# Expert rows, residual and row statistics of two token batches during the first max pass of attention 2: VectorE's part goes to GpSimd and ScalarE

## The chip, the cores and the metric

The program runs on one core of a Trainium2 chip: TensorE (PE, with its weight loads PEld), VectorE (DVE), ScalarE (ACT), GpSimd (POOL), SyncE (SP, which issues DMAs here) and 16 DMA engines. The metric is device time in microseconds for one execution; before the change it is 2075.04 us, the median of three runs (2073.84 to 2077.59).

## What is computed

Two layers on 2048 tokens (4 batches of 512) of width 256. Layer 0 is self-attention and a top-3 mixture of 12 experts whose output is scaled by one factor per batch. Layer 1 is attention against 4096 stored keys and values with 16 heads, and a second mixture of experts. Each of the four parts reads a layer norm of its input and is added to it:

```python
x = x + _L0_attn_ref(_layernorm(x), ...)
x = x + _L0_ffn_ref(_layernorm(x), ...)
x = x + _L1_attn_ref(_layernorm(x), ...)
x = x + _L1_ffn_ref(_layernorm(x), ...)

# the end of _L0_ffn_ref, out is the sum of a token's expert rows:
pooled = out.mean(axis=1)                                   # one mean per batch
phi = sigmoid(relu(pooled @ Wp1 + bp1) @ Wp2 + bp2)
phi_mask = (phi > 0.7).astype(out.dtype)[:, :, None]
return out * (1.0 - phi_mask * 0.8)

# _layernorm
m = jnp.mean(x, axis=axis, keepdims=True)
v = jnp.var(x, axis=axis, keepdims=True)
return (x - m) / jnp.sqrt(v + eps)
```

The seam between the second and the third part is the place of the change: for each batch the three expert rows of a token are added up, the batch's mean of the sum is taken, a factor comes out of it, the factor times the sum is added to `x`, and mean and variance of each new row of `x` are needed for the norm ahead of attention 2.

## The kernel before

**Layout.** Tokens lie on partitions: `x`, `acc` are 128 partitions x 16 tiles x 256 columns; batch c owns the tiles 4c to 4c+3 (TB is 4, NB is 4, D is 256, S is 512). `acc` holds the bias part of the expert output, `expert_sums[c]` the three rows per token that were scattered to memory and are loaded back by `load_sums` (three DMAs of 512 KB for a batch; batch 2's lie in the buffer `pring`, batch 3's in `last_rows`).

**Blocks.** The program is a row of blocks. Each engine has its own list of instructions in a block, in the order in which the code issues them, and all five meet at a block's end. There is no scheduler: the order is that of the code, and semaphores (`wait_ge`, `then_inc`) tie the engines.

**The block of the change** starts after the experts and ends where the rows of softmax maxima of the first attention stage are loaded. It finishes batches 0 and 1 first, one after the other. Then comes a loop over NH = 32 max units (`for u in range(NH)`, in the list of `pe` and in that of `dve`): in each, TensorE multiplies keys by queries into two banks of PSUM (`max_unit`, line 1117), and VectorE takes the maximum of each row over them (`max_reduce`, line 1123). The units alternate between two pairs of banks, so TensorE may be up to two units ahead of VectorE. Tables keyed by u hang further work between the units:

- `PIECE` (TensorE): the four transposes of batch 1's normed tiles (`turn_tile`, line 180), then the four pieces of batch 1's query projection (`query_piece`, line 1207). ScalarE copies what they give (lines 175, 1217, 1220), GpSimd splits off the low half (`leave`, line 1225).
- `ADD` (VectorE): at u = 4 `add_rows(2)` adds batch 2's expert rows to `acc` (lines 1405 and 1411). Batch 3's are added by GpSimd at line 1296.
- `POOLED` (TensorE): per tile of batches 2 and 3 two products with a column of ones (`pool_tokens`, line 1310), 8 tiles in all, at u = 5 to 8 and 14 to 17. `TAKE_POOLED` (VectorE) scales the result out of PSUM.
- `FAC_HIDDEN`, `FAC_SUMMED` (TensorE) and `FACTOR` (VectorE): the factor of batches 2 and 3 in small steps.
- `RESIDUAL` (VectorE): at u = 28 and 30 `residual(c)` (line 1449: x = acc * factor + x over 128x1024) and `stats_of(c)` (lines 1456, 1459, 1461).

After the last unit VectorE makes a row of maxima out of the parts (lines 1133 to 1147), SyncE stores it and loads it back in another layout (`store_maxima`, `load_maxima`), and the block ends. SyncE's list in this block also loads what the next block needs: after `leave(1, 0)` the stored queries of batch 1 (`load_queries`), then the values (`load_values`, line 1071). All of it must have landed at the block's end.

**The next block** is attention 2: 32 stages of 16 steps, in which TensorE makes scores (line 1697), ScalarE exponentials, TensorE products with the values (line 1712), and VectorE the max units of the following stage. Its first work are six max units that nothing else accompanies.

```python
POOLED = {u0 + i: (c, i) for c, u0 in ((2, 5), (3, 14)) for i in range(TB)}
ADD = {4: 2}
FACTOR = {20: 1, 21: 2, 23: 3, 24: 4, 25: 5, 26: 6, 27: 7}
RESIDUAL = {28: 2, 30: 3}
...
for u in range(NH):
    if u in ADD:
        add_rows(ADD[u])
...
    dve.wait_ge(max_mm, u + 1)
    max_reduce(first_unit(u), 0, 4 + 2 * (u % 2)).then_inc(max_taken, 1)
```

## Time and profile before

| | us |
|---|---|
| median of three runs | 2075.04 |
| lowest, highest | 2073.84, 2077.59 |
| the profiled execution, its own time | 2070.49 |
| its span, first to last instruction | 2068.8 |
| PE busy | 1925.2 (93%) |
| DVE busy | 1558.7 (75%) |
| ACT busy | 1343.4 (65%) |
| POOL busy | 331.4 (16%) |

The busy shares are means over the whole program. In most of it, the attention stages, TensorE is busy without a break; in the block of the change another engine is, so the block has to be looked at by itself: the page's 40 slices show PE at 4, 6 and 9 tenths in the tenth to twelfth slice (465 to 620 us) and at 9 from there on. The profiled execution is 4.55 us below the median, and the 1.69 us between its time and its span lie outside the traced instructions.

### The profile page before, as it was taken

How to read it: one execution, taken by the hardware profiler on the slowest of the kernel's cores; microseconds unless marked ns; L12 is line 12 of the kernel's file. 1: busy time of each engine (PE TensorE's matmuls, PEld its weight loads, DVE VectorE, ACT ScalarE, POOL GpSimd, SP SyncE). 2: the span in 40 equal slices, each digit the busy share in tenths (PEclk: the TensorE clock that was granted, in tenths of full speed). 3: DMA queues.
4: the chain of work that ended last, by engine and by line, in shares of the span. 5: the costliest groups of instructions: out<-in, count | busy, mean ns of one | idle time of the engine just before them, and what ended most of it. 6: DMA issues, size and time to landing. Idle time of an engine off the chain costs nothing. (4 is left out here: it accounts for less than half of the span.)

```text
span 2068.8 us, 40386 instructions
## 1 busy us (share of the span) xinstructions
PE 1925.2 (93%) x15912; PEld 979.8 (47%) x15912; DVE 1558.7 (75%) x2055; ACT 1343.4 (65%) x2648; POOL 331.4 (16%) x331
## 2 busy tenths in 40 slices
PE   8948999984699999999999999999999999998997
PEld 5647899972333333333333333333333333356675
DVE  4564122216889999999999999999999999932555
ACT  3203444430067888888888888888888888874322
POOL 0004344422010100000000000000000000011573
PEclk9968999995579999999999999999999999999998
DMA  4315678848421322112221102222103000011135
GB/s 151 97 64 166 205 254 262 250 139 191 49 19 25 64 54 25 23 26 24 33 39 22 21 22 31 31 36 27 20 12 92 9 10 9 9 37 39 52 102 168
DMA packets 168433, 150.45 MB, mean 73 GB/s; under 512 B 89610, under 2 KB 136694, under 8 KB 167478
## 3 DMA queue, kind: packets, MB, share of 16 engines
q1 hardware_dynamic: 158838, 122.16, 25.4%
q0 software_dynamic: 9408, 25.70, 3.9%
q8 instruction: 128, 2.10, 0.4%
q14 instruction: 59, 0.48, 0.1%
HBM read 108.30 MB, written 32.37 MB: 68 GB/s over the span
## 5 line engine op out<-in xcount | busy, mean ns | idle before, releaser
L1123 DVE TENSOR_REDUCE maxp<-banks 128x2 f32<-128x1024 f32 x1024 | 1236.7, 1221 | 34.9 <-PE banks L1117 34.7
L1832 ACT ACTIVATE pring<-banks 128x512 f32<-128x512 f32 x2048 | 1110.7, 597 | 198.5 <-PE banks L1697 77.4
L1712 PE MATMUL banks<-pring,vcur 128*17 128x256 f32 x8192 | 642.3, 387 | 9.0 <-ACT osb L1826 8.1
L1697 PE MATMUL banks<-qst,kst 50*128 50x512 f32 x2048 | 512.0, 497 | 0.0
L1117 PE MATMUL banks<-kst,qst 50*128 50x512 f32 x2048 | 421.7, 409 | 40.7 <-DVE maxp L1123 18.3
L1697 PEld LDWEIGHTS banks<-qst,kst 50*128 50x128 f32 x2048 | 192.4, 184 | 430.6 <-ACT pring L1832 409.4
L1712 PEld LDWEIGHTS banks<-pring,vcur 128*17 128x17 f32 x8192 | 138.8, 95 | 380.6 <-issue 193.1
L843 ACT ACTIVATE hT<-banks,b 128x128 f32<-128x128 f32 x295 | 107.8, 367 | 187.8 <-PE banks L779 172.9
L1117 PEld LDWEIGHTS banks<-kst,qst 50*128 50x128 f32 x2048 | 198.0, 190 | 62.3 <-DVE maxp L1123 38.3
L981 DVE TENSOR_SCALAR yo<-banks,wblock 128x256 f32<-128x256 f32 x59 | 28.6, 484 | 224.8 <-PE banks L788 224.8
L1669 POOL TENSOR_TENSOR osb<-osb,pairs 64x512 f32<-64x512 f32 x31 | 39.5, 1274 | 724.8 <-DMA pairs<-osb 724.8
L779 PE MATMUL banks<-xgT,w1r 128*128 128x128 f32 x1180 | 143.3, 277 | 1.0 <-issue 1.0
L779 PEld LDWEIGHTS banks<-xgT,w1r 128*128 128x128 f32 x1180 | 138.0, 193 | 1.8 <-issue 1.4
L788 PE MATMUL banks<-w2all,hT 128*128 x590 | 137.8, 381 | 0.0
L788 PEld LDWEIGHTS banks<-w2all,hT 128*128 128x128 f32 x590 | 107.6, 190 | 15.0 <-issue 2.7
L1674 POOL TENSOR_TENSOR osb<-osb,pairs 64x512 f32<-64x512 f32 x31 | 39.6, 1277 | 436.9 <-DMA pairs<-reciprocals 436.9
L732 POOL DMA_INDIRECT expert_rows<-yo,target_i x59 | 61.3, 1038 | 157.0 <-DVE yo L981 152.0
L2175 PE MATMUL banks<-wgu,xgT 128*128 x156 | 52.6, 459 | 0.0
L2423 DVE COPY xgT<-banks 128x256 f32<-128x256 f32 x39 | 16.6, 425 | 37.9 <-PE banks L2188 37.9
L175 ACT COPY xnT<-banks 128x512 f32<-128x512 f32 x12 | 6.4, 589 | 55.1 <-PE banks L180 55.1
L2093 POOL DMA_INDIRECT expert_rows<-yo,target_i x39 | 38.5, 987 | 19.7 <-ACT yo L2281 11.4
L2218 PE MATMUL banks<-wd,hT 88*128 x156 | 40.3, 380 | 1.2 <-DVE hT L2439 1.2
(335 smaller groups left out, 1245.1 us busy)
## 6 DMA issues: line engine op xcount, KB each, us to landing
w1r<-in_L_ffn_w SPq DMA_DIRECT2D x59, 640.0 KB
kst<-key_parts SPq DMA_DIRECT2D x18, 512.0 KB
key_parts<-ksp SPq DMA_DIRECT2D x32, 256.0 KB, 3.1
w2all<-in_L_ffn_w SPq DMA_DIRECT2D x12, 640.0 KB, 7.9
qst<-query_parts SPq DMA_DIRECT2D x90, 64.0 KB
kf<-in_kT SPq DMA_DIRECT2D x16, 256.0 KB, 5.6
vcur<-in_v SPq DMA_DIRECT2D x16, 256.0 KB, 9.0
yb<-expert_rows SPq DMA_DIRECT2D x8, 512.0 KB, 5.5
```

What stands on the lines that cost most here:

```text
L732: nc.gpsimd.indirect_dma_start(placed, bass.IndirectOffsetOnAxis(ap=target_i[:, b:b + 1], axis=0), yo[b % YO][:], None).then_inc(y_out[b % ...
L779: mm = nc.tensor.matmul(ps[:, HB + n % HR, 0:P], w1r[b % W1R][:, k, i * P:(i + 1) * P], xgT[b % 2][:, k, :], start=(k == 0), stop=(k == KD ...
L788: mm = nc.tensor.matmul(ps[:, YB + b % 2, 0:D], hT[b % 2][:, i, :], w2all[:, bass.ds(e, 1), i, :].rearrange("p o d -> p (o d)"), start=(i ...
L843: nc.scalar.activation(hT[b % 2][:, i, :], ps[:, HB + n % HR, 0:P], ACT.Relu, bias=b1[:, bass.ds(e * NI + i, 1)]).then_inc(h_taken, 1)
L1117: mm = nc.tensor.matmul(ps[:, base + r, :], qst[i][rows, hp, qt * P:(qt + 1) * P], keys[rows, hp, kb * 512:(kb + 1) * 512], start=True, st ...
L1123: return nc.vector.tensor_reduce(maxp[:, :, hp, qt, kb], ps[:, base:base + 2, :], X, ALU.max)
L1674: nc.gpsimd.tensor_tensor(osb[0:2 * VR], osb[0:2 * VR], bc[:], ALU.mult).then_inc(out_done, 1)
L1697: nc.tensor.matmul(ps[:, score_bank(n), :], kst[g % 2][rows, h, kt * P:(kt + 1) * P], qst[i][rows, h, :], start=True, stop=True).then_inc( ...
L1712: mm = nc.tensor.matmul(ps[VR * j:VR * j + VC, 7, cols], vcur[g % 2][:, 2 * m + j // 2, 2 * h + j % 2, :], pring[:, (G % 2) * HG + j, cols ...
L1832: nc.scalar.activation(pring[:, n % (2 * HG), :], ps[:, score_bank(n), :], ACT.Exp, scale=float(DH) ** -0.5).then_inc(exp_done, 1)
L2175: mm = nc.tensor.matmul(ps[:, bank, 0:2 * H1], xgT[b % 2][:, k, :], wgu[:, k, bass.ds(experts[b], 1)].rearrange("p o g h -> p (o g h)"), s ...
L2218: mm = nc.tensor.matmul(ps[:, 5 + u % 2, 0:D], hT[u % 2][0:HC, c, :], wd[:, bass.ds(e, 1), c, :].rearrange("p o d -> p (o d)"), start=(c = ...
```

## The change

VectorE's list loses the additions of batch 2, the residual and the statistics of both batches and the first steps of the factor. GpSimd adds the rows of batch 2, then of batch 3, and folds each sum of four tiles to one (two additions more, into the first row of the batch's `expert_sums`), so that TensorE needs two products per batch instead of eight. ScalarE takes the mean out of PSUM, makes the factor's first steps, scales `acc` by the factor, and, after GpSimd has added it to `x`, sums each row of `x` (an activation with an accumulated output), and sums its squared distance from the mean. The last four steps of the factor stay on VectorE, at u = 22 to 25. The tables change, the four transposes come at u = 1 to 4 and the query pieces at u = 6 to 9. The number of bytes that the DMAs move is the same.

```diff
-                ADD = {4: 2}
-                POOLED = {u0 + i: (c, i) for c, u0 in ((2, 5), (3, 14)) for i in range(TB)}
-                POOLED_BANK = {2: 2, 3: 0}
-                TAKE_POOLED = {9: 2, 18: 3}
-                FAC_HIDDEN, FAC_SUMMED = 19, 21
-                FACTOR = {20: 1, 21: 2, 23: 3, 24: 4, 25: 5, 26: 6, 27: 7}
-                RESIDUAL = {28: 2, 30: 3}
-                PIECE = {u0 + i if i < TB else u1 + i - TB: (b, i) for b, u0, u1 in ((1, 5, 10),) for i in range(TB + KD * KD)}
+                POOLED = {10: 2, 18: 3}
+                FAC_HIDDEN, FAC_SUMMED = 20, 21
+                FACTOR = {22: 4, 23: 5, 24: 6, 25: 7}
+                PIECE = {u0 + i if i < TB else u1 + i - TB: (b, i) for b, u0, u1 in ((1, 1, 6),) for i in range(TB + KD * KD)}
...
-                        tiles = slice(TB * 3, TB * 4)
-                        pool.wait_ge(erows_in[3], 16 * TOP0)
...
+                        for n, c in enumerate((2, 3)):
+                            pool.wait_ge(erows_in[c], 16 * TOP0)
+                            for k in range(TOP0):
+                                if k:
+                                    pool.wait_ge(pool_add, TOP0 * n + k)
+                                nc.gpsimd.tensor_tensor(tiles_of(acc, c), tiles_of(acc, c), expert_sums[c][:, k], ALU.add).then_inc(pool_add, 1)
+                            pool.wait_ge(pool_add, TOP0 * (n + 1))
+                            nc.gpsimd.tensor_tensor(expert_sums[c][:, 0, 0:2], acc[:, TB * c:TB * c + 2, :], acc[:, TB * c + 2:TB * c + 4, :],
+                                                    ALU.add).then_inc(rows_folded, 1)
+                            pool.wait_ge(rows_folded, n + 1)
+                            nc.gpsimd.tensor_tensor(folded_rows(c), expert_sums[c][:, 0, 0], expert_sums[c][:, 0, 1], ALU.add
+                                                    ).then_inc(rows_added, 1)
                         for m in range(KD):
                             leave(pool, 1, m)
+                        for n, c in enumerate((2, 3)):
+                            pool.wait_ge(scaled, n + 1)
+                            nc.gpsimd.tensor_tensor(tiles_of(x, c), tiles_of(x, c), tiles_of(acc, c), ALU.add).then_inc(x_added, 1)
...
+                        def pool_folded(c):
+
+                            pe.wait_ge(rows_added, c - 1)
...
+                            for m in range(KD):
+                                mm = nc.tensor.matmul(ps[:, m, c:c + 1], folded_rows(c)[:, m * P:(m + 1) * P], ones[:, 0:1],
+                                                      start=True, stop=True)
+                            mm.then_inc(pooled_mm, 1)
...
                         take_queries(act, 1)
+                        last = slice(2, NB)
+                        for c in (2, 3):
+                            act.wait_ge(pooled_mm, c + 1)
+                            nc.scalar.activation(pooled[:, :, c:c + 1], ps[:, 0:KD, c:c + 1], ACT.Copy, scale=1.0 / S).then_inc(pooled_done, 1)
...
                         exp_of(2, 2, NB)
+                        act.wait_ge(fac_done, 3)
+                        for c in (2, 3):
+                            nc.scalar.activation(tiles_of(acc, c), tiles_of(acc, c), ACT.Copy, scale=fac[:, c:c + 1]).then_inc(scaled, 1)
+                        for n, c in enumerate((2, 3)):
+                            four = slice(TB * n, TB * (n + 1))
+                            act.wait_ge(x_added, n + 1)
+                            for t in range(TB):
+                                nc.scalar.activation(unread(c, t), x[:, TB * c + t, :], ACT.Copy,
+                                                     accum_out=row_sum[:, TB * n + t:TB * n + t + 1]).then_inc(row_sums, 1)
+                            act.wait_ge(row_sums, TB * (n + 1))
+                            nc.scalar.mul(minus_mean[:, four], row_sum[:, four], -1.0 / D).then_inc(means, 1)
+                            nc.scalar.mul(meanvar[:, TB * c:TB * (c + 1), 0], row_sum[:, four], 1.0 / D)
+                            act.wait_ge(means, n + 1)
+                            for t in range(TB):
+                                nc.scalar.activation(unread(c, t), x[:, TB * c + t, :], ACT.Square, bias=minus_mean[:, TB * n + t:TB * n + t + 1],
+                                                     accum_out=square_sum[:, TB * n + t:TB * n + t + 1]).then_inc(squares, 1)
...
-                            if u in ADD:
-                                add_rows(ADD[u])
...
-                            if u in RESIDUAL:
-                                residual(RESIDUAL[u], 2)
-                                stats_of(RESIDUAL[u])
```

The order of the instructions shows what becomes of each engine's list. First VectorE in the loop of the max units, before the change, from its first reduce to the factor's second step (line 1405 and 1411 are the additions, 1486 takes the pooled mean, 1422 is a step of the factor):

```order
L1123 TENSOR_REDUCE maxp<-banks 128x2 x4
L1405 TENSOR_TENSOR acc<-acc,pring 128x1024 x2
L1411 TENSOR_TENSOR acc<-acc,pring 128x256 x4
L1123 TENSOR_REDUCE maxp<-banks 128x2 x5
L1486 TENSOR_SCALAR pooled<-banks 128x2
L1123 TENSOR_REDUCE maxp<-banks 128x2 x9
L1486 TENSOR_SCALAR pooled<-banks 128x2
L1123 TENSOR_REDUCE maxp<-banks 128x2 x2
L1422 TENSOR_SCALAR hp<-banks,bp 128x2
```

And VectorE's whole loop in the change (the last row is the first step after the loop):

```order
L1123 TENSOR_REDUCE maxp<-banks 128x2 x22
L1477 TENSOR_SCALAR ephi<-ephi 128x2
L1123 TENSOR_REDUCE maxp<-banks 128x2
L1480 RECIPROCAL phi<-ephi 128x2
L1123 TENSOR_REDUCE maxp<-banks 128x2
L1483 TENSOR_SCALAR fac<-phi 128x2
L1123 TENSOR_REDUCE maxp<-banks 128x2
L1486 TENSOR_SCALAR fac<-fac 128x2
L1123 TENSOR_REDUCE maxp<-banks 128x2 x7
L1133 TENSOR_REDUCE mneg<-maxp 128x8
```

Twenty-two reduces now stand in a row, and between the last steps and the end there is nothing but reduces; the two additions, the residual and the statistics are gone. GpSimd in the same block, with the lines that go and those that come:

```order
-L1296 TENSOR_TENSOR acc<-acc,last_rows 128x1024 x3
-L1225 TENSOR_TENSOR qsp<-qf,qsp 128x512 x2
-L1240 UNCONDITIONAL_BRANCH
-L1660 UNCONDITIONAL_BRANCH
+L1304 TENSOR_TENSOR acc<-acc,pring 128x1024 x3
+L1306 TENSOR_TENSOR pring<-acc 128x512
+L1309 TENSOR_TENSOR pring<-pring 128x256
+L1304 TENSOR_TENSOR acc<-acc,last_rows 128x1024 x3
+L1306 TENSOR_TENSOR last_rows<-acc 128x512
+L1309 TENSOR_TENSOR last_rows<-last_rows 128x256
+L1233 TENSOR_TENSOR qsp<-qf,qsp 128x512 x2
+L1315 TENSOR_TENSOR x<-x,acc 128x1024 x2
```

The two instructions of `leave` (now line 1233) stand behind ten additions instead of three, and the last two are new behind them. ScalarE's list from the pooled means to the first batch's variance, all of it new but the exponential (line 1397, `ephi`):

```order
+L1411 ACTIVATE pooled<-banks 128x2 x2
+L1413 ACTIVATE hp<-banks,bp 128x2
+L1415 ACTIVATE gp<-hp,wp 128x2
+L1417 ACTIVATE phi<-banks,bp 128x2
+L1397 ACTIVATE ephi<-phi 128x2
+L1421 ACTIVATE acc<-acc,fac 128x1024 x2
+L1426 ACTIVATE pring,row_sum<-x 128x256 x4
+L1429 ACTIVATE minus_mean<-row_sum 128x4
+L1430 ACTIVATE meanvar<-row_sum 128x4
+L1433 ACTIVATE pring,square_sum<-x,minus_mean 128x256 x4
+L1436 ACTIVATE vareps<-square_sum 128x4
```

The last five rows come once more for batch 3, with `last_rows` in the place of `pring`; they are the last thing that ScalarE does in the block.

## Rows read from the trace of the kernel before

**Rows 1.** Windows, the loop of max units to the block's end: busy us (x instructions).

```profile
504.20:570.65 66.45, 37.91 (x118) 19.09 (x118) 55.31 (x71) 3.42 (x7) 9.88 (x5) 0.55 0.47 88
```

**Rows 2.** Timeline, VectorE and GpSimd: start, length, instruction, [idle before <- releaser].

```profile
505.07 4.62 DVE L1123 TENSOR_REDUCE maxp<-banks 128x2 f32<-128x1024 f32 x4 [7.55 <-PE banks L1117]
...
509.60 2.47 DVE L1405 TENSOR_TENSOR acc<-acc,pring 128x1024 f32<-128x1024 f32 x2
...
512.11 7.87 DVE L1411 TENSOR_TENSOR acc<-acc,pring 128x256 f32<-128x256 f32 x4
512.20 7.50 POOL L1296 TENSOR_TENSOR acc<-acc,last_rows 128x1024 f32<-128x1024 f32 x3 [8.63 <-DMA last_rows<-expert_rows]
```

**Rows 3.** Timeline, VectorE's residual of batch 2, the reduces behind it, the last ones.

```profile
554.37 1.27 DVE L1449 SCALAR_TENSOR_TENSOR x<-acc,fac,x 128x1024 f32<-128x1024 f32 x1
...
557.61 2.35 DVE L1123 TENSOR_REDUCE maxp<-banks 128x2 f32<-128x1024 f32 x2
...
563.11 2.35 DVE L1123 TENSOR_REDUCE maxp<-banks 128x2 f32<-128x1024 f32 x2
```

**Rows 4.** Timeline, the start of the next block, TensorE and VectorE.

```profile
570.71 1.22 PE L1117 MATMUL banks<-kst,qst 50*128 50x512 f32 x4 [9.90 <-PEq L1240]
571.54 11.41 DVE L1123 TENSOR_REDUCE maxp<-banks 128x2 f32<-128x1024 f32 x10 [5.17 <-PE banks L1117]
```

**Rows 5.** Timeline, TensorE: a pooled tile, a transpose, max units around query pieces.

```profile
521.90 1.01 PE L1310 MATMUL banks<-ones,acc 128*128 128x1 f32 x4
...
522.77 0.67 PE L180 MATMUL banks<-ident,xn 128*128 128x128 f32 x2
...
527.23 0.80 PE L1117 MATMUL banks<-kst,qst 50*128 50x512 f32 x2
...
529.96 0.79 PE L1117 MATMUL banks<-kst,qst 50*128 50x512 f32 x2
...
533.63 0.50 PE L1117 MATMUL banks<-kst,qst 50*128 50x512 f32 x2
...
535.12 0.83 PE L1117 MATMUL banks<-kst,qst 50*128 50x512 f32 x4
```

**Rows 6.** Timeline, a GpSimd instruction with two inputs beside a reduce.

```profile
533.60 1.27 POOL L1225 TENSOR_TENSOR qsp<-qf,qsp 128x512 fp32r<-128x512 f32 x1 [13.90 <-ACT qf L1220]
...
534.17 1.23 DVE L1123 TENSOR_REDUCE maxp<-banks 128x2 f32<-128x1024 f32 x1 [0.25 <-PE banks L1117]
```

**Rows 7.** Groups by form: GpSimd's additions; VectorE's for batches 0 and 1: busy, mean ns.

```profile
L1296 POOL TENSOR_TENSOR acc<-acc,last_rows 128x1024 f32<-128x1024 f32 x3 | 7.3, 2449 | 8.8 <-DMA last_rows<-expert_rows 8.6
...
L1411 DVE TENSOR_TENSOR acc<-acc,kst 128x256 f32<-128x256 f32 x8 | 2.9, 420 | 0.1
```

**Rows 8.** Groups by form, ScalarE: with a bias tile, with an accumulated output, a plain copy.

```profile
L843 ACT ACTIVATE hT<-banks,b 128x128 f32<-128x128 f32 x295 | 107.8, 367 | 187.8 <-PE banks L779 172.9
...
L2281 ACT COPY yo<-banks 128x256 f32<-128x256 f32 x39 | 14.5, 372 | 29.1 <-PE banks L2218 29.1
...
L537 ACT ACTIVATE pm<-banks,nmax 128x512 f32<-128x512 f32 x16 | 11.0, 687 | 25.5 <-DVE nmax L586 25.5
...
L537 ACT ACTIVATION_READ_ACCUMULATOR pm<-banks,nmax 128x1 f32 x16 | 3.1, 193 | 0.0
```

**Rows 9.** Tile `pring`: its loads and their landing; timeline: the store behind `leave`.

```profile
L1203 SPq DMA_DIRECT2D pring<-expert_rows x3: 507/507/585, 493.0 to 494.2; - x3
...
DMA to landing us min/median/max: 11.2/11.9/13.1
...
534.95 0.36 SPq L1237 DMA_DIRECT2D query_parts<-qsp  x1
```

**Rows 10.** Windows of 5 us: after PE busy come PEld, DVE, ACT, POOL, PEclk, DMA share.

```profile
560.00:565.00 5.00, 0.80 (x2) 0.29 (x2) 4.90 (x12) 0.00 (x0) 0.00 (x0) 0.50 0.00 0
...
585.00:590.00 5.00, 5.00 (x28) 1.45 (x26) 2.46 (x3) 2.42 (x5) 0.00 (x0) 0.50 0.01 3
...
605.00:610.00 5.00, 5.00 (x52) 1.72 (x48) 5.00 (x5) 4.44 (x9) 0.00 (x0) 1.00 0.00 0
```

More of the change, by code:

```diff
@@ L1186, in build @@
                 FEW = KEYS // 4
[L1187 to L1194 removed]
+                POOLED = {10: 2, 18: 3}
+                FAC_HIDDEN, FAC_SUMMED = 20, 21
+                FACTOR = {22: 4, 23: 5, 24: 6, 25: 7}
+                PIECE = {u0 + i if i < TB else u1 + i - TB: (b, i) for b, u0, u1 in ((1, 1, 6),) for i in range(TB + KD * KD)}
+                rows_folded, hidden_taken, scaled, x_added, row_sums, means, squares = l1_sems(
+                    "rows_folded hidden_taken scaled x_added row_sums means squares")
+                row_sum, minus_mean, square_sum = (sb(n, [P, 2 * TB], F32, qs) for n in ("row_sum", "minus_mean", "square_sum"))
                 def first_unit(n):
@@ L1204, in load_sums, with tiles_of, folded_rows, unread @@
                                      ).then_inc(erows_in[c] if c else first_in[k], 16)
+                def tiles_of(t, c):
+                    return t[:, TB * c:TB * (c + 1), :]
+                def folded_rows(c):
+                    return expert_sums[c][:, 1, 0]
+                def unread(c, t):
+                    return expert_sums[c][:, 2, t]
                 def query_piece(m, k):
@@ L1290, in _ @@
                         apply_of(pool, 1)
-                        tiles = slice(TB * 3, TB * 4)
-                        pool.wait_ge(erows_in[3], 16 * TOP0)
-                        for k in range(TOP0):
-                            if k:
-                                pool.wait_ge(pool_add, k)
-                            w = nc.gpsimd.tensor_tensor(acc[:, tiles, :], acc[:, tiles, :], expert_sums[3][:, k], ALU.add)
-                            w.then_inc(pool_add if k < TOP0 - 1 else rows_added, 1)
+                        for n, c in enumerate((2, 3)):
[10 more added lines that the diff above has]
+                                                    ).then_inc(rows_added, 1)
@@ L1350, in _ @@
                                         pe.wait_ge(main.taken, KD * (b + 1))
-                                        pe.wait_ge(pooled_done, 3)
+                                        pe.wait_ge(q_left, KD * b)
                                     query_piece((i - TB) // KD, (i - TB) % KD)
@@ L1390, in _ @@
                         take_queries(act, 1)
-                        exp_of(2, 2, NB)
+                        last = slice(2, NB)
+                        for c in (2, 3):
+                            act.wait_ge(pooled_mm, c + 1)
+                            nc.scalar.activation(pooled[:, :, c:c + 1], ps[:, 0:KD, c:c + 1], ACT.Copy, scale=1.0 / S).then_inc(pooled_done, 1)
+                        act.wait_ge(phi_mm, 2 * 2 + 1)
+                        nc.scalar.activation(hp[:, last], ps[:, 0, 8:10], ACT.Relu, bias=bp1[:, 0:1]).then_inc(hidden_taken, 1)
@@ new lines, in _ @@
+                        act.wait_ge(hidden_taken, 1)
+                        nc.scalar.activation(gp[:, last], hp[:, last], ACT.Copy, scale=wp2[:, 0:1]).then_inc(gp_done, 1)
+                        act.wait_ge(phi_mm, 2 * 2 + 2)
+                        nc.scalar.activation(phi[:, last], ps[:, 0, 16:18], ACT.Identity, bias=bp2[:, 0:1]).then_inc(phi_done, 1)
+                        exp_of(2, 2, NB)
+                        act.wait_ge(fac_done, 3)
+                        for c in (2, 3):
+                            nc.scalar.activation(tiles_of(acc, c), tiles_of(acc, c), ACT.Copy, scale=fac[:, c:c + 1]).then_inc(scaled, 1)
@@ new lines, in _ @@
+                        for n, c in enumerate((2, 3)):
[11 more added lines that the diff above has]
+                                                     accum_out=square_sum[:, TB * n + t:TB * n + t + 1]).then_inc(squares, 1)
+                            act.wait_ge(squares, TB * (n + 1))
+                            nc.scalar.activation(vareps[:, TB * c:TB * (c + 1)], square_sum[:, four], ACT.Copy, scale=1.0 / D,
+                                                 bias=EPS).then_inc(main.var_done, 1)
@@ L1538, in build @@
             EARLY = 6
+            ON_VECTOR = 2
             plan = schedule()
@@ L1916, in front_results @@
                                 wait_unit(dve, units)
-                                norm_stats(dve, NB + b, rows, main)
+                                norm_stats(dve, ON_VECTOR + b, rows, main)
                                 dve.wait_ge(main.rstd_done, NB + b + 1)
```

24 lines of the change are left out of this document (6 added, 18 removed).

## The prediction

> **What bounds the kernel now.** The chain of waits, followed back from the last instruction, reaches only to the second mixture of experts, so it says nothing of this place. I went by the views of one stretch instead: first the windows, to see which engine fills the stretch from the first max unit to the block's end; then the timeline of that engine, to see what it does; then the groups by form, for prices.
>
> In the stretch of 66.45 us VectorE is busy for 55.31, TensorE for 37.91, GpSimd for 9.88 and ScalarE for 3.42 [rows 1]. VectorE is the bound here, and two engines are nearly free. VectorE's reduces begin at 505.07 [rows 2], and the last ends at 563.11 + 2.35 = 565.46 [rows 3], so its line is 60.39 us long. Where nothing hinders them ten reduces take 11.41 us [rows 4], 1.141 each, so 32 need 36.5. The additions of batch 2 take 2.47 + 7.87 = 10.34 [rows 2]; the reader should see that the four narrow ones take 7.87 beside GpSimd's additions, 1.97 each, where the same form takes 0.420 elsewhere [rows 7]. From the residual to the next reduce it is 557.61 - 554.37 = 3.24 [rows 3], and there are two of these, 6.48. That leaves 60.39 - 36.5 - 10.34 - 6.48 = 7.1 for small steps and for waits on TensorE. From the last reduce to the next block it is 570.71 - 565.46 = 5.25 [rows 3, 4]: the row of maxima goes to memory and back.
>
> **VectorE's line after the change.** The 16.8 us of additions, residuals and statistics go. Of the 7.1 us of waits, a part goes and a part comes:
> - Four units with transposes. TensorE needs 0.80 + 0.67 for such a unit [rows 5] against VectorE's 1.141, so at most 0.33 each, 1.3 in all. TensorE may run ahead of VectorE, and I take 0.7.
> - Four units with query pieces. A unit takes 529.96 - 527.23 = 2.73 at TensorE's lower clock and 535.12 - 533.63 = 1.49 at the higher [rows 5]; the max unit itself, 0.80 and 0.50 long, tells which is which. In this execution the four took 535.12 - 527.23 = 7.89, 3.3 over VectorE's pace. All at the lower clock would be 6.4 over it, all at the higher 1.4. Now they come after less work of TensorE than before, so more of them may run slowly: I take 4.8.
> - Two folded tiles instead of eight pooled ones. A tile costs 1.01 beside a unit's 0.80 [rows 5], so at most 0.67 each, 1.3 for two; I take 0.6.
> - Four small steps of the factor, and at u = 22 the wait for ScalarE. From unit 20 on there are two products (1.01 as above), two short activations, one product and two more activations, each activation no dearer than the 0.367 of a wider one [rows 8]. That is 2.5 to 3.0 us beside two reduces, 2.3. Between 0 and 0.9 with the steps; I take 0.6.
>
> The sum of these is 6.7, between 1.4 and 9.9. VectorE's line is then 36.5 + 6.7 = 43.2 us and ends at 548.3, and with the unchanged 5.25 behind it the maxima have landed at 553.5.
>
> **ScalarE's line.** It now ends with work that nothing follows in the block. The factor is ready seven reduces before VectorE's end, at 548.3 - 8.0 = 540.3. ScalarE scales 128x1024: no row has it. From 0.367 for 128 columns and 0.687 for 512 [rows 8] a column costs 0.83 ns, and 1024 come to 1.11. GpSimd adds it to x, 2.45 [rows 7]. Two handovers at 0.1 (three additions of 2.449 fill 7.50 us [rows 2, 7], 0.08 a gap). So ScalarE starts on batch 2 at 544.1. Per batch there are four plain activations of 256 columns, 0.372, four with a bias tile, 0.367 + 128 x 0.83 ns = 0.474, and eight readings of the accumulator, 0.193 [rows 8]. Three small ones come to 0.26 each (0.367 less 128 columns). With 0.24 for three waits on its own results a batch takes 5.95 if the readings add up fully, and 4.15 if all but the last of a row of four lie beside the next activation. I take the middle, 5.05, as no row shows such activations back to back: 10.1 for both. Batch 3's x is ready at 546.5, ahead of need. ScalarE ends at 554.2, between 552.4 and 556.0. That is 0.7 behind the maxima, so ScalarE ends the block by a little: the two lines are nearly even.
>
> **What stays hidden.** GpSimd has been free since 503.57 (8.63 idle before 512.20 [rows 2]), and batch 2's rows have landed at 494.2 + 13.1 = 507.3 at the latest [rows 9]. A batch takes 7.50 for the additions, 1.27 for the wide fold [rows 6] and 0.68 for the narrow (by the 2.3 ns a column that 1.27 and 2.449 give), with gaps 9.6. So the folds are ready at 516.9 and 526.5. TensorE asks for the first after unit 10, near 505.07 + 11.4 + 5.5 = 522.0, and for the second after unit 18, near 531.4. Both have about 5 us to spare; past that, TensorE stands there, the units queued behind it stand, and VectorE with them. Behind the additions stands `leave`: its first half is done at 527.8 instead of 534.95 [rows 9], so SyncE's loads come 7.1 us earlier. Before, the DMA queues are empty from 560 on [rows 10], 25.1 us after that store; now that is 552.9 at the latest, just ahead of ScalarE. Seven more semaphores are cleared once after attention, for which no row has a price; against bounds of microseconds I count nothing.
>
> **The sum.** The block ends at 554.2 instead of 570.71, 16.5 us sooner, and nothing behind it knows when it began: the next block starts from a meeting of all engines, and TensorE is busy without a break from there on [rows 10]. The profiled execution would take 2070.49 - 16.5 = 2054.0. It stood 4.55 below the median, and I forecast from the median: 2075.04 - 16.5 = **2058.5 us**. Bounds: VectorE's line may be 5.3 shorter or 3.2 longer (1.4 and 9.9 for 6.7), and behind it the end comes 0.7 sooner if the maxima are last, or 1.9 later by ScalarE's upper price: 2052.5 to 2063.6 if all falls on one side.
>
> **Rivals.**
> 1. *VectorE's reduces are held up by GpSimd.* GpSimd now works beside reduces for 2 x 9.5 + 2 x 2.45 = 23.8 us. The narrow additions of rows 2 show what such a hold-up looks like: 1.97 instead of 0.420. If every reduce had to stand while a GpSimd instruction runs, VectorE would be 23.8 us longer: 2082.3, slower than before. It decides once more than 16.5 of the 23.8 are lost. Against it: a GpSimd instruction with two inputs kept 1.27 and the reduce beside it 1.23 [rows 6]; a reduce reads PSUM, not two tiles of SBUF as those additions do. The Trainium skill (SBUF — State Buffer, "SBUF: two separate sides") has GpSimd and VectorE lock a shared pair of ports for a whole instruction, and on VectorE's side only where two inputs lie in SBUF or a two-port mode runs; by that rule, with which both rows agree, the 23.8 cost nothing. 0.05.
> 2. *GpSimd's line becomes the bound.* If each of its ten instructions had to wait for a running reduce, up to 1.2 us apiece, the second fold would be 12 us later, 7.1 beyond its slack: 2065.6. Against it rows 6 again, and that the forecast leaves 5 us. The Trainium skill (GPSIMD Engine Reference, "Engine selection") speaks against the move as such: elementwise additions belong on VectorE, GpSimd being about twice as slow with two inputs. The rows agree on the price, 2.449 against 2.47 for two [rows 2, 7]; but that rule turns into time only in this rival, where GpSimd ends last. 0.06.
> 3. *TensorE's clock.* The next block begins at the lower of its two levels, 1.2 GHz (granted 0.50), at which 28 matmuls start in 5 us; at 2.4 GHz it is 52 [rows 10]. Each microsecond longer at the lower level costs 1 - 28/52 = 0.46. The rise came between 590 and 605 [rows 10], 20 to 34 us into the block. What TensorE does in the loop is now denser in one place and shorter in all, so it may come 10 us sooner or later: 2053.9 or 2063.1. 0.07 and 0.10.
> 4. *The loads end the block.* If values and queries land no sooner than they did, the end is near 560 and the time 2064.3. Against it the earlier `leave`. 0.05.
> 5. *It saves nothing,* since a wait that I don't see takes up what VectorE gives: 0.03. That the change doesn't do what it says is excluded by the order: the additions and residuals are gone from VectorE's list, and ScalarE's has no table load among the new rows.
>
> **How the numbers follow.** The forecast, with its bounds, gets 0.64. Faster are it and rivals 2, 3 and 4: 0.92. A measurement of this kernel can tell some 0.2% from no change, 4.1 us; within it lies rival 5, 0.03, and beyond it on the other side rival 1, 0.05. The range goes from rival 3's sooner rise to rival 2, 2053.5 to 2065.5, and leaves out rivals 1 and 5 and the outermost part of the bounds, where all of them fall on one side.
>
> **What would show it.** In the profile after: 22 reduces with no other VectorE instruction among them; the reduces still at 1.14 to 1.22 beside GpSimd's additions (rival 1 if not); TensorE's two fold products without a wait for GpSimd (rival 2 if not); the last reduce near 548; ScalarE's last activation near 554 and the next block's first matmul right behind it. If that matmul waits for a DMA, or comes later than 557, the sum is wrong; if it comes near 554 and the time is not 12 to 21 us lower, rival 3 has to carry the difference.

## The result, and the profile after

The changed kernel takes **2054.19 us**, the median of four runs (2048.88 to 2056.56), against 2074.44 (2073.69 to 2077.59) for the kernel before in runs beside it. The ratio is 0.9895 with a 95% interval of 0.9878 to 0.9912. Of the 2075.04 us shown ahead of the prediction that is 21.8 us, between 18.3 and 25.3. The profiled execution took 2053.05 us with a span of 2051.3.

The windows of the changed kernel follow: the loop of max units to the block's end, which answers to [rows 1], and then three stretches of 5 us in the next block, which answer to the last two of [rows 10]. The columns are those of rows 1 and rows 10.

```profile
504.67:553.09 48.42, 34.05 (x94) 14.22 (x94) 38.26 (x40) 15.11 (x52) 25.30 (x15) 0.57 0.65 121
...
565.00:570.00 5.00, 5.00 (x28) 1.73 (x28) 2.81 (x3) 2.17 (x4) 0.00 (x0) 0.50 0.06 4
570.00:575.00 5.00, 5.00 (x48) 1.64 (x48) 4.30 (x4) 4.14 (x8) 0.00 (x0) 0.91 0.02 5
575.00:580.00 5.00, 4.89 (x50) 1.72 (x48) 5.00 (x5) 4.46 (x9) 0.00 (x0) 1.00 0.00 0
```

VectorE's busy time fell from 55.31 to 38.26, ScalarE's rose from 3.42 to 15.11 and GpSimd's from 9.88 to 25.30. The stretch is 18 us shorter. TensorE's granted clock in the next block is 0.50, its lower level, from 565 to 570, and 0.91 in the mean of the 5 us after.

The timeline of the changed kernel over the same stretch, VectorE, GpSimd, ScalarE, SyncE's queue and the TensorE rows that matter (start, length, instruction, idle time before it and what ended that):

```profile
505.53 7.73 DVE L1123 TENSOR_REDUCE maxp<-banks 128x2 f32<-128x1024 f32 x6 [6.85 <-PE banks L1117]
...
507.70 7.23 POOL L1304 TENSOR_TENSOR acc<-acc,pring 128x1024 f32<-128x1024 f32 x3 [2.96 <-DMA pring<-expert_rows]
...
514.41 1.23 DVE L1123 TENSOR_REDUCE maxp<-banks 128x2 f32<-128x1024 f32 x1 [1.15 <-PE banks L1117]
...
516.35 0.73 POOL L1309 TENSOR_TENSOR pring<-pring 128x256 f32<-128x256 f32 x1
...
516.84 1.23 DVE L1123 TENSOR_REDUCE maxp<-banks 128x2 f32<-128x1024 f32 x1 [1.20 <-PE banks L1117]
...
517.05 7.22 POOL L1304 TENSOR_TENSOR acc<-acc,last_rows 128x1024 f32<-128x1024 f32 x3
...
518.32 1.23 DVE L1123 TENSOR_REDUCE maxp<-banks 128x2 f32<-128x1024 f32 x1 [0.25 <-PE banks L1117]
...
519.80 11.41 DVE L1123 TENSOR_REDUCE maxp<-banks 128x2 f32<-128x1024 f32 x10 [0.25 <-PE banks L1117]
...
520.03 0.61 PE L1327 MATMUL banks<-ones,pring 128*128 128x1 f32 x4
...
525.70 0.73 POOL L1309 TENSOR_TENSOR last_rows<-last_rows 128x256 f32<-128x256 f32 x1
...
529.72 1.01 PE L1327 MATMUL banks<-ones,last_rows 128*128 128x1 f32 x4
...
535.95 9.70 SPq L1071 DMA_DIRECT2D vcur<-in_v  x4
...
538.56 0.16 DVE L1486 TENSOR_SCALAR fac<-fac 128x2 f32<-128x2 f32 x1
538.62 8.01 DVE L1123 TENSOR_REDUCE maxp<-banks 128x2 f32<-128x1024 f32 x7
...
538.75 2.19 ACT L1421 ACTIVATE acc<-acc,fac 128x1024 f32<-128x1024 f32 x2 [3.96 <-DVE fac L1486]
...
539.98 4.67 POOL L1315 TENSOR_TENSOR x<-x,acc 128x1024 f32<-128x1024 f32 x2 [11.09 <-ACT acc L1421]
...
542.37 0.42 ACT L1426 ACTIVATE pring<-x 128x256 f32<-128x256 f32 x1 [1.43 <-POOL x L1315]
542.69 0.19 ACT L1426 ACTIVATION_READ_ACCUMULATOR pring<-x 128x1 f32 x1
542.78 0.40 ACT L1426 ACTIVATE pring<-x 128x256 f32<-128x256 f32 x1
543.09 0.19 ACT L1426 ACTIVATION_READ_ACCUMULATOR pring<-x 128x1 f32 x1
543.18 0.40 ACT L1426 ACTIVATE pring<-x 128x256 f32<-128x256 f32 x1
...
547.57 1.11 SPq L1099 DMA_DIRECT2D maxima<-mrows  x1
...
550.62 0.20 ACT L1436 ACTIVATE vareps<-square_sum 128x4 f32<-128x4 f32 x1
550.87 0.58 SPq L1106 DMA_DIRECT2D qst<-maxima  x2
...
553.12 1.22 PE L1117 MATMUL banks<-kst,qst 50*128 50x512 f32 x4 [7.91 <-PEq L1248]
```

Five things are to be read here.

- **VectorE's line** goes from 505.53 to 538.62 + 8.01 = 546.63, so it is 41.10 us long instead of 60.39: 19.29 shorter.
- **The reduces beside GpSimd's additions** keep their length: ten fill 11.41 us, 1.141 each, while GpSimd adds from 517.05 to 524.27. Four of the narrow additions took 7.87 in such a place [rows 2].
- **TensorE does not wait for the folds.** The first is ready at 516.35 + 0.73 = 517.08 and is used at 520.03, the second at 526.43 and 529.72: 2.95 and 3.29 us to spare.
- **ScalarE is not last.** From 542.37 to 550.62 + 0.20 = 550.82 it does both batches in 8.45 us, and the next block begins 2.3 us later. Each reading of the accumulator starts 0.09 before its activation ends, and the next activation 0.10 before the reading ends, so a row of them goes at 0.40 apiece. Two activations without a reading between them overlap as well, by 0.09 (the two of 128x1024 are 1.14 us long each and take 2.19 together), so a reading of 0.19 adds about 0.1 to a row. The Trainium skill (ScalarE: Activation LUTs, "What ACT_TABLE_LOAD costs") says that activations back to back overlap by some 93 ns; the trace agrees, 0.09 for the two of 128x1024, and shows as much on either side of a reading.
- **The end is the maxima's trip.** From the store of the maxima to their reload is 550.87 - 547.57 = 3.30 us of SyncE's time. From the last reduce to the next block's first matmul it is 553.12 - 546.63 = 6.49, where it was 5.25.

From the first reduce to the next block's first matmul it is 47.59 us instead of 65.64. The block is **18.05 us shorter**.

The DMA view of the changed kernel, 545 to 554 us in 40 slices of 0.225 us, says why the trip is longer. Each digit is the busy share of the 16 DMA engines in tenths:

```profile
DMA  9999999799999999999932100000000100000000
```

They are full until about 549.5 and drain by 550.4: the loads of the values, issued from 535.95 on, are still running when the maxima are to go to memory. Before, the share was 0.00 from 560 to 565 [rows 10], and store and reload came behind that, 2.02 us apart:

```profile
566.40 0.61 SPq L1099 DMA_DIRECT2D maxima<-mrows  x1
...
568.42 0.58 SPq L1106 DMA_DIRECT2D qst<-maxima  x2
```

### The profile page after: what moved, and what is told of

Read it like the earlier page. It is cut to its first block and busy times, and to the rows that moved or that the text cites. A ratio compares the mean times of both kernels' runs of the same rounds, so it can differ in the third digit from the quotient of the medians.

```text
span 2051.3 us, 40368 instructions
## 1 busy us (share of the span) xinstructions
PE 1920.6 (94%) x15888; PEld 976.5 (48%) x15888; DVE 1541.8 (75%) x2024; ACT 1355.7 (66%) x2693; POOL 347.4 (17%) x340
## 5 line engine op out<-in xcount | busy, mean ns | idle before, releaser
L2460 DVE COPY xgT<-banks 128x256 f32<-128x256 f32 x39 | 16.6, 425 | 38.0 <-PE banks L2225 38.0
L2124 POOL DMA_INDIRECT xg<-normed_rows,source_i x39 | 38.6, 991 | 12.2 <-issue 10.1
```

## The experiments

Four numbers are read from each trace: the **block**, from the first reduce to the next block's first matmul; **VectorE's line**, from the first reduce to the last one's end; the **trip**, from there to that matmul; and the **clock's rise**, from that matmul to the first attention product shorter than 0.8 us, which tells that TensorE runs at its higher level (eight of these products take 1.05 us where the granted clock is 0.50, and 0.63 where it is 1.00). Where something else than the trip ended the block, its column is empty. A time with a ratio is a median of several runs set against runs of the kernel before beside it; the other times are single executions. Block, line, trip and rise are read from one execution each.

| kernel | time, us | ratio (95%) | block | line | trip | rise |
|---|---|---|---|---|---|---|
| before, profiled | 2070.49 | | 65.64 | 60.39 | 5.25 | 23.1 |
| e0_before_again | 2075.24 | | 65.66 | 60.48 | 5.18 | 16.7 |
| e0_before_third | 2077.13 | | 66.55 | 61.44 | 5.11 | 18.7 |
| changed | 2054.19 | 0.9895 (0.9878 to 0.9912) | 47.59 | 41.10 | 6.49 | 18.7 |
| e1_again | 2054.54 | 0.9905 (0.9886 to 0.9925) | 47.66 | 40.62 | 7.04 | 20.9 |
| e1_third | 2055.68 | | 47.98 | 40.87 | 7.11 | 21.0 |
| e2_residual_back | 2056.74 | 0.9922 (0.9896 to 0.9948) | 52.59 | 47.46 | 5.13 | 16.6 |
| e3_adds_apart | 2067.05 | 0.9968 (0.9955 to 0.9982) | 59.21 | 54.02 | 5.19 | 16.6 |
| e4_values_early | 2050.65 | 0.9887 (0.9866 to 0.9908) | 45.78 | 40.75 | 5.03 | 23.1 |
| e6_scalar_longer | 2057.24 | | 50.10 | 40.90 | | 18.9 |
| e7_adds_on_vector | 2057.69 | | 50.49 | 45.39 | 5.10 | 18.9 |
| e8_tensor_kept_busy | 2055.62 | 0.9922 (0.9905 to 0.9939) | 49.73 | 41.90 | | 14.6 |
| e9_tiles_not_folds | 2061.27 | | 52.95 | 46.19 | | 21.0 |

**Both kernels again** (e1_again and e1_third the changed one, e0_before_again and e0_before_third the one before; no edit).

> The changed kernel, unaltered, once more, to get its time against the kernel before from more runs. Its profile showed the block of the change 18.0 us shorter, the first attention stage another 2 us shorter because TensorE's clock rose 17.5 us into it instead of 22.2, and 2 us given back later. Theory A (the saving is the block's, VectorE's line plus the way of the maxima through memory): 17 to 20 us less than before, and the mean granted clock of a run tells its place in the spread. Rival B (something outside the block gains too, a fixed amount): 21 us or more in the median.

> The kernel before, unaltered, one more profile, to see which of its lengths repeat. Theory A: the block is 66.5 us again to 0.3. Rival B or the clock: the first attention stage's part at the lower clock, 22.2 us in the first profile and 14 to 21 in five profiles of shorter blocks, is chance from run to run and comes out anywhere in that range; if it is 22 again, the shorter block lets the clock rise sooner.

> The kernel before, a third profile. The block 66 us again; from the next block's start to the first attention product at the higher clock it was 23.1 and 16.7 us: chance, so anywhere from 14 to 24.

> The changed kernel, a third profile. The block 48 us again; from the next block's start to the first attention product at the higher clock it was 18.7 and 20.9 us: chance, so anywhere from 14 to 24. If the changed kernel lies well below the one before in three against three, the shorter block does bring the clock up sooner.

The block repeats to within 0.4 us in the changed kernel and 0.9 in the one before, and the three pairs give 18.0 to 18.6 us between them. A difference of less than about a microsecond between two rows of the table is therefore not told apart from such scatter. The rise of the clock does not repeat: 23.1, 16.7 and 18.7 us before, 18.7, 20.9 and 21.0 after. The two sets overlap, so no effect of the change on the clock is to be seen in them. Over the six and 17 runs beside e1_again the medians lie 17.4 us apart, the means 19.2, which is what theory A of e1_again expected and not the 21 or more of its rival.

**VectorE's residual and statistics put back** (e2_residual_back): batches 2 and 3 get their residual and statistics on VectorE, in units 28 and 30 as before; GpSimd's last two additions and ScalarE's scaling and statistics go. GpSimd's row additions and the folds stay.

```diff
                 FACTOR = {22: 4, 23: 5, 24: 6, 25: 7}
+                RESIDUAL = {28: 2, 30: 3}
...
-                            nc.gpsimd.tensor_tensor(tiles_of(x, c), tiles_of(x, c), tiles_of(acc, c), ALU.add).then_inc(x_added, 1)
...
+                            if u in RESIDUAL:
+                                residual(RESIDUAL[u], 2)
+                                stats_of(RESIDUAL[u])
```

> The changed kernel with the residual and the row statistics of batches 2 and 3 put back on VectorE at units 28 and 30, as before the change; additions and folds stay on GpSimd. Theory A (VectorE's line is the bound): the block is 6.5 us longer than in the changed kernel, about 54.9 instead of 48.4, the time 10 to 13 us below before. Rival C (ScalarE's line ends the block or nearly so, so that taking its tail away gives something back): less than 5 us longer.

The timeline of that kernel, VectorE's two residuals with the reduces behind them, and the next block's first matmul:

```profile
542.41 1.28 DVE L1474 SCALAR_TENSOR_TENSOR x<-acc,fac,x 128x1024 f32<-128x1024 f32 x1
...
545.65 2.35 DVE L1123 TENSOR_REDUCE maxp<-banks 128x2 f32<-128x1024 f32 x2
...
547.92 1.27 DVE L1474 SCALAR_TENSOR_TENSOR x<-acc,fac,x 128x1024 f32<-128x1024 f32 x1
...
551.16 2.35 DVE L1123 TENSOR_REDUCE maxp<-banks 128x2 f32<-128x1024 f32 x2
...
558.64 0.79 PE L1117 MATMUL banks<-kst,qst 50*128 50x512 f32 x2 [9.78 <-PEq L1249]
```

A residual with its statistics takes 545.65 - 542.41 = 3.24, as before [rows 3], and the line is 47.46 - 41.10 = 6.36 us longer. The block is only 5.0 longer, where 6.5 were expected, since the trip falls back to 5.13: the store of the maxima comes 6.9 us later, and its reload follows after 2.02 us, as in the kernel before. So the move of residual and statistics is worth 6.4 us on VectorE, of which the later end of the line hides 1.4.

**GpSimd's additions held back in the kernel before** (e3_adds_apart): the kernel before, in which GpSimd waits for VectorE's last narrow addition.

```diff
                         pool.wait_ge(erows_in[3], 16 * TOP0)
+                        pool.wait_ge(erows_done, 3 * TB)
```

> The kernel before with one wait more: GpSimd starts its three additions for batch 3 only after VectorE has finished those of batch 2. Nothing is moved. Theory D (of the 10.3 us that the additions of batch 2 took, 6.2 were VectorE standing while GpSimd held what both need): the four narrow additions take 0.42 each instead of 1.97, VectorE's line is 5 to 6 us shorter, and so is the block. Rival: they stay near 2 us each, or TensorE's waits take up what is won: 0 to 2 us.

Its timeline, VectorE's additions of batch 2 and GpSimd's first one of batch 3:

```profile
508.83 2.47 DVE L1406 TENSOR_TENSOR acc<-acc,pring 128x1024 f32<-128x1024 f32 x2
...
511.33 1.43 DVE L1412 TENSOR_TENSOR acc<-acc,pring 128x256 f32<-128x256 f32 x4
...
512.91 2.34 POOL L1297 TENSOR_TENSOR acc<-acc,last_rows 128x1024 f32<-128x1024 f32 x1 [10.03 <-DVE acc L1412]
```

The four narrow additions take 1.43 instead of 7.87 [rows 2], VectorE's line is 60.39 - 54.02 = 6.37 us shorter, and the ratio of 0.9968 is 6.6 us of 2071.95. GpSimd starts 512.91 - 504.29 = 8.62 us behind the first reduce instead of 512.20 - 505.07 = 7.13, so 1.5 later. So 6.4 of the 10.34 us that the prediction counted as "additions" were VectorE standing while GpSimd's additions of 2.45 us ran beside them. The trace of the kernel before shows it one by one, VectorE's second to fourth narrow addition and GpSimd's three:

```profile
512.20 2.54 POOL L1296 TENSOR_TENSOR acc<-acc,last_rows 128x1024 f32<-128x1024 f32 x1 [8.63 <-DMA last_rows<-expert_rows]
...
512.45 2.57 DVE L1411 TENSOR_TENSOR acc<-acc,pring 128x256 f32<-128x256 f32 x1
...
514.82 2.40 POOL L1296 TENSOR_TENSOR acc<-acc,last_rows 128x1024 f32<-128x1024 f32 x1
...
514.95 2.55 DVE L1411 TENSOR_TENSOR acc<-acc,pring 128x256 f32<-128x256 f32 x1
...
517.30 2.40 POOL L1296 TENSOR_TENSOR acc<-acc,last_rows 128x1024 f32<-128x1024 f32 x1
...
517.43 2.56 DVE L1411 TENSOR_TENSOR acc<-acc,pring 128x256 f32<-128x256 f32 x1
```

The first narrow addition began ahead of GpSimd, at 512.11, and was followed 0.34 later by the next. Each of the other three runs for about the whole of the GpSimd addition beside it and ends 0.28 or 0.29 behind that one's end. The 1.97 of [rows 2] is thus a mean of one addition that was not held up and three that were. The Trainium skill (SBUF — State Buffer, "SBUF: two separate sides") says that a VectorE instruction with two inputs in SBUF and a GpSimd instruction that reads SBUF exclude each other for a whole instruction, whichever comes first; the trace agrees, 2.56 for an addition with GpSimd beside it against 0.36 here. A third of the change's gain was to be had from one wait.

**VectorE's additions put back in the changed kernel** (e7_adds_on_vector): batch 2's additions run on VectorE again in unit 4, with GpSimd's fold, and all that it does after, behind them.

```diff
+                ADD = {4: 2}
...
+                            if c == 2:
+                                pool.wait_ge(erows_done, TB * NB - TB)
...
+                            if u in ADD:
+                                add_rows(ADD[u])
```

> The changed kernel with the additions of batch 2 back on VectorE at unit 4; GpSimd folds them afterwards and starts batch 3's additions only then, so the two never add at once. All else is as changed. Theory D (alone, VectorE adds a batch in 4.0 us; the other 6.3 us of before were the hold-up): VectorE's line is 4.0 us longer than in the changed kernel, 45 instead of 41, and the block 3 to 4. Rival (the additions cost VectorE what they took before): 10 us longer.

The line is 45.39 - 41.10 = 4.29 us longer: the additions cost 2.47 + 1.43 = 3.9 undisturbed, as in e3, and the waits 0.4. The block is 2.9 longer, just under the 3 to 4 expected; the rest is again the trip, 5.10.

**ScalarE's line made longer** (e6_scalar_longer): five copies of 128x1024 behind ScalarE's last statistics, whose results nobody reads.

```diff
+                        for c in range(NB):
+                            nc.scalar.copy(tiles_of(acc, c), tiles_of(x, 2))
+                        nc.scalar.copy(expert_sums[3][:, 0], tiles_of(x, 2))
```

> The changed kernel with five copies of 128x1024 more at the end of ScalarE's list in the block (their results are not used). Two of this size took 2.19 us there, so about 4.9 us. In the changed kernel ScalarE's last activation ended 2.3 us ahead of the next block. Theory A (the maxima end the block, ScalarE has 2.3 us to spare): the block ends 2.6 us later, with ScalarE now last. Rival C (the forecast: ScalarE ends it): 4.9 us later.

The timeline of that kernel, the end of ScalarE's line and the next block's first matmul:

```profile
550.57 0.21 ACT L1436 ACTIVATE vareps<-square_sum 128x4 f32<-128x4 f32 x1
550.68 3.87 ACT L1439 COPY acc<-x 128x1024 f32<-128x1024 f32 x4
...
554.46 1.04 ACT L1440 COPY last_rows<-x 128x1024 f32<-128x1024 f32 x1
...
555.79 1.22 PE L1117 MATMUL banks<-kst,qst 50*128 50x512 f32 x4 [10.62 <-PEq L1248]
```

ScalarE now ends at 555.50 and the block right behind it. Its line is 4.7 us longer than the 550.78 at which the statistics end, and the block 2.5 longer. If ScalarE had ended the block by 0.7, as the prediction had it, all of the added time would have shown. So ScalarE has 2.2 us to spare, as the timeline after says.

**The value loads issued earlier** (e4_values_early): the changed kernel, with SyncE's four loads of values moved ahead of the last two stores of queries.

```diff
                         store_half(sp, 0, 1)
+                        for h in range(HG):
+                            load_values(sp, 0, h)
                         store_half(sp, 1, 0)
...
                         store_half(sp, 1, 1)
-                        for h in range(HG):
-                            load_values(sp, 0, h)
```

> The changed kernel with the four loads of the values issued ahead of the store that waits for GpSimd, so that they have landed before the row of maxima goes to memory and back. Theory A1 (that way took 6.46 us instead of 5.25 because the value loads were still in the DMA queues when it began): it takes about 5.2 again and the block is 1.2 us shorter, ScalarE still ending ahead of it. Rival: it stays at 6.4, or the values now delay the query loads by as much.

The timeline of that kernel, the loads, the last reduces, the maxima's store and reload, the end of ScalarE and the next block's first matmul:

```profile
509.72 10.88 SPq L1071 DMA_DIRECT2D vcur<-in_v  x4
...
537.16 8.00 DVE L1123 TENSOR_REDUCE maxp<-banks 128x2 f32<-128x1024 f32 x7
...
546.10 0.61 SPq L1099 DMA_DIRECT2D maxima<-mrows  x1
...
548.12 0.54 SPq L1106 DMA_DIRECT2D qst<-maxima  x2
...
549.16 0.21 ACT L1436 ACTIVATE vareps<-square_sum 128x4 f32<-128x4 f32 x1
...
550.19 1.22 PE L1117 MATMUL banks<-kst,qst 50*128 50x512 f32 x4 [6.44 <-PEq L1248]
```

And its DMA view, 542 to 551 us, in the same 40 slices:

```profile
DMA  0000000000000000000000003000000000000000
```

The store starts on empty queues, its issue takes 0.61 again instead of 1.11, store to reload takes 2.02 instead of 3.30, and the trip 5.03. That shows that the value loads were what made the trip longer. The block is 45.78, and ScalarE's end at 549.37 now lies 0.8 ahead of it. The kernel has the lowest median of the study, 2050.65 us, 3.9 below e1_again on the same chip. 1.9 of it are the block; for the other 2.0 the traces show nothing, and the intervals of the two ratios overlap, so a gain in time over the changed kernel is not shown.

**TensorE kept busy to the block's end** (e8_tensor_kept_busy): e4 with products that nobody reads, one in each unit from 22 on and 20 behind the last.

```diff
+                            if u > FAC_SUMMED:
+                                unread_unit(2)
+                        for n in range(20):
+                            unread_unit(2 + n % 2)
```

> The changed kernel with early value loads, and on TensorE one more product of 512 columns after each of the units 22 to 31 and twenty after the last, whose results nobody reads, so that TensorE does not stand idle for the 8 us before attention. Theory E (what TensorE did before the block's end decides how long attention starts at the lower clock, and each such microsecond costs 0.46): the clock is up within a few us of the block's end, and the first stage ends 4 to 9 us sooner against the block's end. Rival: the first units of attention leave TensorE idle again and the clock falls or never rises there: 0 to 2 us, or a loss if the products hold up the units.

The timeline of that kernel, the unread products and the next block's first matmul:

```profile
545.34 9.16 PE L1351 MATMUL banks<-kst,qst 48*128 48x512 f32 x21
...
554.79 1.22 PE L1117 MATMUL banks<-kst,qst 50*128 50x512 f32 x4 [0.30 <-PEq L1248]
```

The fast products begin 14.6 us into the next block, the earliest of all runs, and its first stage ends 51.4 us after its start, against 55.0 in e4. But the products run until 554.50 and end the block themselves, 4 us later than in e4. The kernel is slower than e4, 2055.62 against 2050.65. That TensorE rose sooner because it had not paused is what one trace suggests; 16.6 us came without it in e2 and e3, so it is not shown.

**Tiles instead of folds** (e9_tiles_not_folds): GpSimd adds as in the changed kernel but does not fold, TensorE takes four tiles of each batch in units 10 to 13 and 18 to 21, and the factor's steps come two units later.

```diff
-                POOLED = {10: 2, 18: 3}
-                FAC_HIDDEN, FAC_SUMMED = 20, 21
-                FACTOR = {22: 4, 23: 5, 24: 6, 25: 7}
+                POOLED = {u0 + i: (c, i) for c, u0 in ((2, 10), (3, 18)) for i in range(TB)}
+                FAC_HIDDEN, FAC_SUMMED = 22, 23
+                FACTOR = {24: 4, 25: 5, 26: 6, 27: 7}
```

> The changed kernel without the folds: TensorE takes the mean from the four tiles of each batch, eight products of a tile pair of halves, at units 10 to 13 and 18 to 21, and the factor's steps come two units later. Theory F (a pooled tile at the lower clock costs 1.01 on TensorE beside a unit's 0.72, so six more of them cost VectorE some 0.45 each): VectorE's line is 2 to 3 us longer than the changed kernel's 41.1; ScalarE, now two units later, is last, and the block 2 to 4 us longer. Rival (TensorE runs ahead and hides them): VectorE's line the same to 0.5 us.

VectorE's line is 46.19, 5.1 us longer where 2 to 3 were expected, and the block 5.4 longer, with ScalarE last: it ends at 559.64, and the next block starts at 559.95. The query pieces ran longer at the lower clock here: VectorE's waits for them are 1.15, 1.50, 1.50 and 0.74 us, where the changed kernel has 1.15, 1.20, 0.25 and 0.25. That is 2.0 of the 5.1, so the folds themselves are worth about 3, by subtraction and from one execution. The two additions by which GpSimd folds a batch, 1.99 us, cost nothing where they lie.

## Why the prediction had the mechanism and missed the size

The forecast was 2058.5, a saving of 16.5 us. The ratio takes 21.8 us off 2075.04, which gives 2053.25, 5.3 below the forecast (by the second ratio it would be 2055.3, 3.2 below); the medians of 2054.19 and 2054.54 lie 4 below it. The block lost 18.05 us. The mechanism was the one forecast: VectorE's line was the bound, it got shorter, and what was moved stayed hidden behind it. Three terms of the sum were mis-sized, and with one of them the path's last step was wrong: ScalarE did not end the block, the trip of the maxima did. A fourth step, that nothing outside the block differs, did not hold between the executions compared.

- **VectorE's waits, "the sum of these is 6.7": too large.** They measured 41.10 - 36.5 = 4.6. The query pieces were taken at 4.8, on the ground that more of them might run at the lower clock. Two of four did: VectorE waited 1.15 and 1.20 us for them, and 0.25 for each of the others. From the end of the first six reduces to the start of the ten it is 519.80 - 513.26 = 6.54, 3.1 over the 3.4 of the three reduces between. That was 3.3 in [rows 5]. The two other profiles of the changed kernel give 2.6 and 2.9, e8 3.9 and e9 5.1, so 3.3 was the better guess, and 4.8 was not out of reach. The turns cost 0.88 of a forecast 0.7 (six reduces in 7.73), the folds and the factor's steps 0.6 together of 1.2. So VectorE's line lost 19.29 and not 17.2.
- **ScalarE's two batches, "10.1 for both": too large, and so the wrong engine last.** They measured 8.45. The chain ahead of them was right: 3.65 us from the factor at 538.72 to the first statistics at 542.37, forecast 3.76. So ScalarE did not end the block, which took 0.7 from the saving in the sum. That 8.45 lies near the lower bound's 8.3 is chance: the terms named for that bound (eight activations, two readings, three small ones and the waits) add up to 4.79 a batch and not to 4.15, so to 9.6 for both, and the middle to 10.7. Activations and readings cost 3.8 a batch, as that bound has them. The small ones were too dear, forecast at 0.26 each and measured 0.12 apart, and so were the waits, forecast at 0.08 and measured at 0.03.
- **The trip, "the unchanged 5.25": too small.** It measured 6.49 to 7.11. The prediction did see that the queues might be full until 552.9, and asked only whether these loads would land too late (its fourth rival). They did not, but they slowed the maxima's own small transfers; e4 shows it, with a trip of 5.03. A line that ends 19 us sooner meets transfers that had long been over.

The three together turn 16.5 into 19.29 - 1.24 = 18.05 us, the block's. They pull in different directions (2.1 and 0.7 more saved, 1.24 less), so part of their errors cancel, and they account for only 1.55 of the 5.3 us.

What went as forecast: the ten reduces beside GpSimd's additions kept 1.141 (the first rival's hold-up is excluded, and e3 shows that it exists for instructions with two inputs); the folds were ready at 517.08 and 526.43, forecast 516.9 and 526.5, though with some 3 us to spare instead of 5, because TensorE came sooner (the second rival is excluded); the loads did not end the block.

Where VectorE's 19.29 us came from can be told in parts, each tried alone, in one profiled execution: 6.37 were the hold-up of the narrow additions by GpSimd (e3), 4.29 the additions proper (e7), 6.36 residual and statistics (e2). These are 17.0. The 2.3 left are a remainder: the folds, which e9 prices at about 3 in another arrangement, the factor's steps, which were not tried alone, and the query pieces.

The rest of the 5.3 us lies outside the block, and that is the fourth step. The prediction put everything outside the block at nothing ("nothing behind it knows when it began") and went by the median of the kernel before. Three profiled executions of each kernel show where their time lies, in us:

| | up to the first reduce | block | behind it, to the end of the span |
|---|---|---|---|
| before, and its two repeats | 505.07, 508.85, 510.08 | 65.64, 65.66, 66.55 | 1498.1, 1499.0, 1498.7 |
| changed, and its two repeats | 505.53, 505.63, 505.12 | 47.59, 47.66, 47.98 | 1498.2, 1496.8, 1500.7 |

Behind the block both have a mean of 1498.6: the premise held there in the mean, and a gain from a sooner rise of the clock (the third rival) does not show. The mean spans lie 20.8 us apart. 18.2 of that are the block, and 2.6 lie ahead of it, where the two kernels have the same work and two of the three executions of the kernel before took 3 to 5 us longer. Why they did stays open. Over the 17 runs of the kernel before, time goes with how long TensorE was granted the lower level (correlation 0.92), which fits such a difference from run to run and is no proof of its cause. So 18 us are shown as the change's, and the 2 to 4 us by which the ratios (19.7 and 21.8) exceed it are not shown to come from it; 18.05 lies inside the second interval (15.5 to 23.6) and just outside the first (18.3 to 25.3).

## What to carry to other kernels

Before work is moved off an engine that waits, look at who holds it up: a third of this gain lay in one instruction group whose rows read 1.97 us for a form that takes 0.42 elsewhere, and one wait in the kernel before would have brought it. When a line is made shorter, look at what its end will now meet: the small store and load at its end ran into transfers that had been over before, and issuing those earlier took the trip from 6.49 to 5.03. Where a range of states was seen (a clock at two levels), take the mix that the trace shows, and keep the guess at a worse one for the range. When the forecast is one part of a long program, look at several executions of the kernel before to see how much the other parts vary: here by up to 5 us, as much as the forecast was off.

## What the runs showed of the hardware

- A reading of ScalarE's accumulator, 0.19 us long, lies beside the activations on either side of it by 0.09 to 0.10. With readings between them it was 0.40 us from one activation of 256 columns to the next, 0.49 with a bias tile, so a reading adds about 0.1.
- A store of 16 KB followed by its reload took 2.02 us from issue to issue on empty queues, and 3.30 to 3.95 (e1_third) behind four loads of 256 KB each that had been issued in the 12 us before.
- Beside a GpSimd addition a reduce from PSUM kept its 1.141 us, and a VectorE addition of 256 columns with both inputs in SBUF went from 0.36 to 2.56, ending 0.28 or 0.29 us behind the end of the GpSimd addition. GpSimd's additions were held up far less, 2.45 in the mean against 2.35 in e3.
